# The last experts and their capped gate in one block, with the expert results kept in SBUF

## What was changed

`experts_block` and the capped half of `gate_block` become one block, `capped_experts_block`, in which TensorE runs the experts while VectorE finds the gates. ScalarE copies each expert's result from PSUM to SBUF (Y, all eight experts). When the gates are known, VectorE makes the scaled sums from Y, first for tokens 0 to 511 and then for the rest, starting from the residual, and each half is stored as soon as it is done. TensorE transposes the candidates after up(1) and the kept marks before down(7). The router, the constant 0 to 7 and the experts' weights are loaded at the start of the self attention's block. In both gates the one-hots are made by two operations over all tiles with broadcast operands in place of one for each tile and rank; the first gate also issues its difference before it looks up the indices and multiplies the one-hots by the weights in two operations. The store block is gone.

```diff
-def gate_block(nc, tag, A, T, xT, gate_w, comb, cap):
+def gate_block(nc, tag, A, T, xT, gate_w, comb):
...
-                last = nc.vector.max(top[:, i, :], score[:, i, :])
+                last = nc.vector.max(top[:, i, :], L[:, i, :])
             chain.link(last)
+            nc.vector.tensor_tensor(dif[:], top[:, :, 1], top[:, :, 0], ALU.subtract).then_inc(dif_ready, 1)
             for i in range(NT):
-                last = nc.vector.max_index(idx[:, i, :], top[:, i, :], score[:, i, :])
+                last = nc.vector.max_index(idx[:, i, :], top[:, i, :], L[:, i, :])
             chain.link(last)
             chain.link(nc.vector.tensor_copy(idf[:], idx[:]))
-            if cap:
-                chain.link(nc.vector.tensor_copy(w[:], top[:, :, 0:2]))
-            else:
-                nc.vector.tensor_tensor(dif[:], top[:, :, 1], top[:, :, 0], ALU.subtract).then_inc(dif_ready, 1)
-                dve.wait_ge(ex_ready, 1)
-                chain.link(nc.vector.tensor_scalar(den[:], ex[:], 1.0, None, ALU.add))
-                chain.link(nc.vector.reciprocal(w[:, :, 0], den[:]))
-                chain.link(nc.vector.tensor_tensor(w[:, :, 1], ex[:], w[:, :, 0], ALU.mult))
-            for i in range(NT):
-                for s in range(2):
-                    last = nc.vector.tensor_scalar(one[:, s, i, :], iota[:], idf[:, i, s:s + 1], w[:, i, s:s + 1],
-                                                   ALU.is_equal, ALU.mult)
+            last = pick_experts(nc, one, iota, idf)
             chain.link(last)
...
+            dve.wait_ge(ex_ready, 1)
+            chain.link(nc.vector.tensor_scalar(den[:], ex[:], 1.0, None, ALU.add))
+            chain.link(nc.vector.reciprocal(w[:, :, 0], den[:]))
+            chain.link(nc.vector.tensor_tensor(w[:, :, 1], ex[:], w[:, :, 0], ALU.mult))
+            for k in range(2):
+                last = nc.vector.tensor_tensor(one[:, k], one[:, k], w[:, :, k].unsqueeze(2).broadcast_to([P, NT, E]), ALU.mult)
+            chain.link(last)
+            nc.vector.tensor_tensor(comb[:], one[:, 0, :, :], one[:, 1, :, :], ALU.add)
     m.close()
+
+
+def pick_experts(nc, one, iota, idf):
+
+
+    for k in range(2):
+        last = nc.vector.tensor_tensor(one[:, k], iota[:].unsqueeze(1).broadcast_to([P, NT, 8]),
+                                       idf[:, :, k].unsqueeze(2).broadcast_to([P, NT, 8]), ALU.is_equal)
+    return last
...
-def experts_block(nc, tag, A, T, xT, comb, w1, w2, F, func, out, base, factor, add):
+def capped_experts_block(nc, A, T, xT, base, add, out):
...
+    Y = m.sb(f"{tag}_Y", [P, E, NT, D])
...
         @block.sync
         def _(sp):
-            for e in range(E):
-                sp.dma_start(W1[:, e, :], w1[e]).then_inc(loaded[e], 16)
-                sp.dma_start(W2[:, e, :, :], w2[e].rearrange("(c p) n -> p c n", p=P)).then_inc(loaded[e], 16)
+            for b in range(2):
+                sp.wait_ge(res_ready, b + 1)
+                sp.dma_start(T["out"][0, b * HALF:(b + 1) * HALF, :].rearrange("(i p) d -> p i d", p=P),
+                             out[:, 4 * b:4 * b + 4, :]).then_inc(stored, 16)
+            sp.wait_ge(stored, 32)
 
         @block.tensor
         def _(pe):
@@ -1237,15 +1221,18 @@
                 pe.wait_ge(acted, C * (e + 1))
                 for b in range(2):
                     if e >= 1:
-                        pe.wait_ge(added, 2 * (e - 1) + b + 1)
+                        pe.wait_ge(y_kept, 2 * (e - 1) + b + 1)
                     for i in range(4 * b, 4 * b + 4):
                         for c in range(C):
                             last = nc.tensor.matmul(yp[:, b, i - 4 * b, :], hT[:, e % 2, c, i * P:(i + 1) * P],
                                                     W2[:, e, c, :], start=(c == 0), stop=(c == C - 1))
                     last.then_inc(downed, 1)
 
+            pe.wait_ge(T["moe_loaded"], 16 * (2 * E + 2))
+            for i in range(NT):
+                last = nc.tensor.matmul(lp[:, i, :], xT[:, i * P:(i + 1) * P], gw[:], start=True, stop=True)
+            last.then_inc(logits, 1)
             for e in range(E):
-                pe.wait_ge(loaded[e], 32)
                 for c in range(C):
                     n = e * C + c
                     if n >= 2:
@@ -1254,44 +1241,92 @@
                         last = nc.tensor.matmul(hp[:, n % 2, hf, :], W1[:, e, c * P:(c + 1) * P],
                                                 xT[:, hf * HALF:(hf + 1) * HALF], start=True, stop=True)
                     last.then_inc(upped, 1)
+                if e == 1:
+                    pe.wait_ge(cand_ready, 1)
+                    for i in range(NT):
+                        last = nc.tensor.transpose(cp[0:E, i // 4, i % 4 * P:(i % 4 + 1) * P], cand[:, i, :], T["ident"][:])
+                    last.then_inc(candT, 1)
                 if e >= 1:
                     down(e - 1)
+            pe.wait_ge(kept_ready, 1)
+            for i in range(NT):
+                last = nc.tensor.transpose(bp[:, i, :], kept[:, i * P:(i + 1) * P], T["ident"][0:E, 0:E])
+            last.then_inc(keptT, 1)
             down(E - 1)
 
         @block.scalar
         def _(act):
+            def keep_y(e):
+                for b in range(2):
+                    act.wait_ge(downed, 2 * e + b + 1)
+                    nc.scalar.activation(Y[:, e, 4 * b:4 * b + 4, :], yp[:, b, :, :], ACT.Copy).then_inc(y_kept, 1)
+
+            act.wait_ge(dif_ready, 1)
+            nc.scalar.activation(pr[:], sh[:], ACT.Exp).then_inc(ex_ready, 1)
             for e in range(E):
                 for c in range(C):
                     n = e * C + c
                     act.wait_ge(upped, n + 1)
                     if e >= 2:
                         act.wait_ge(downed, 2 * (e - 1))
-                    nc.scalar.activation(hT[:, e % 2, c, :], hp[:, n % 2, :, :].rearrange("p a q -> p (a q)"), func).then_inc(acted, 1)
+                    nc.scalar.activation(hT[:, e % 2, c, :], hp[:, n % 2, :, :].rearrange("p a q -> p (a q)"),
+                                         ACT.Relu).then_inc(acted, 1)
+                if e >= 1:
+                    keep_y(e - 1)
+            keep_y(E - 1)
 
         @block.vector
         def _(dve):
             chain = Chain(dve, own)
+            dve.wait_ge(logits, 1)
+            chain.link(nc.vector.tensor_copy(L[:], lp[:]))
+            chain.link(nc.vector.tensor_reduce(dif[:], L[:], AX.X, ALU.max))
+            nc.vector.tensor_tensor(sh[:], L[:], dif[:].unsqueeze(2).broadcast_to([P, NT, E]),
+                                    ALU.subtract).then_inc(dif_ready, 1)
+            dve.wait_ge(ex_ready, 1)
+            chain.link(nc.vector.tensor_reduce(den[:], pr[:], AX.X, ALU.add))
+            chain.link(nc.vector.reciprocal(rden[:], den[:]))
+            chain.link(nc.vector.tensor_tensor(sh[:], pr[:], rden[:].unsqueeze(2).broadcast_to([P, NT, E]), ALU.mult))
+            for i in range(NT):
+                last = nc.vector.max(top[:, i, :], sh[:, i, :])
+            chain.link(last)
+            for i in range(NT):
+                last = nc.vector.max_index(idx[:, i, :], top[:, i, :], sh[:, i, :])
+            chain.link(last)
+            chain.link(nc.vector.tensor_copy(idf[:], idx[:]))
+            chain.link(pick_experts(nc, one, iota, idf))
+            nc.vector.tensor_tensor(hot[:], one[:, 0, :, :], one[:, 1, :, :], ALU.add)
+            for k in range(2):
+                last = nc.vector.tensor_tensor(onew[:, k], one[:, k], top[:, :, k].unsqueeze(2).broadcast_to([P, NT, E]), ALU.mult)
+            chain.link(last)
+            chain.link(nc.vector.tensor_tensor(G[:], onew[:, 0, :, :], onew[:, 1, :, :], ALU.add))
+
+            nc.vector.scalar_tensor_tensor(out=cand[:], in0=hot[:], scalar=-1.0, in1=G[:], op0=ALU.add,
+                                           op1=ALU.add).then_inc(cand_ready, 1)
+            dve.wait_ge(candT, 1)
+            chain.link(nc.vector.tensor_copy(ranks[:, 0, :], cp[0:E, :, :].rearrange("p a q -> p (a q)")))
+
+            for r in range(MOE_CAP // 8):
+                chain.link(nc.vector.max(best[:, r % 2, :], ranks[:, r % 2, :]))
+                chain.link(nc.vector.match_replace(ranks[:, (r + 1) % 2, :], best[:, r % 2, :], ranks[:, r % 2, :], -2.0))
+            nc.vector.tensor_scalar(kept[:], ranks[:, (MOE_CAP // 8) % 2, :], -2.0, None, ALU.is_equal).then_inc(kept_ready, 1)
+            dve.wait_ge(keptT, 1)
+            chain.link(nc.vector.tensor_tensor(comb[:], G[:], bp[:], ALU.mult))
             k = 0
-            for e in range(E):
-                for b in range(2):
-                    dve.wait_ge(downed, 2 * e + b + 1)
-                    if k >= 2:
-                        dve.wait_ge(added, k - 1)
+            for b in range(2):
+                for e in range(E):
+                    dve.wait_ge(y_kept, 2 * e + b + 1)
+                    if e >= 1:
+                        dve.wait_ge(added, k)
                     for i in range(4 * b, 4 * b + 4):
```

(125 more changed lines are left out.)

## The program it belongs to

```python
# layer 1's second half, x: 1024 tokens of 128 numbers
x = x + tanh(g_ffn[1]) * L1_ffn(layernorm(x))      # whose last step is y = y + moe(rmsnorm(y, g2))

CAP = ceil(512 * 2 * 1.25 / 8)                     # 160 tokens for each of 8 experts
def _moe(x, w_router, w1, w2):
    xf = x.reshape(t, d)
    probs = softmax(xf @ w_router, axis=-1)
    g, eidx = top_k(probs, 2)                      # two experts for each token
    fg, fe = g.reshape(t * 2), eidx.reshape(t * 2)
    masked = where(fe[None, :] == arange(E)[:, None], fg[None, :], -inf)
    vals, idx = top_k(masked, CAP)                 # each expert keeps its 160 highest gates
    gates = where(isfinite(vals), vals, 0.0)
    xe = xf[tok_of[idx]]
    h = relu(einsum('ecd,edf->ecf', xe, w1))       # 128 -> 256
    ye = einsum('ecf,efd->ecd', h, w2) * gates[..., None]
    return zeros_like(xf).at[tok].add(ye)
```

## The kernel as it stood

| | |
|---|---|
| Time, median of 3 runs | 3072.34 us (3069.78 to 3073.29) |
| Profiled execution: time, span | 3076.0 us, 3073.9 us |
| Busy over the span: PE, DVE, ACT | 84%, 75%, 52% |
| rms2's transposed output complete; block of the last gate begins (its first DMA issue) | 2927.7 us; 2928.45 us |
| One-hots of the first gate, 16 operations | 1236.40 to 1239.59 us |
| Self attention: first load issued; first shift store issued; first score | 2684.62; 2700.09; 2709.99 us |
| Self attention, 2700 to 2850 us: PE busy, granted clock | 142.06 us, 0.63 |
| 2955 to 3000 us: PE busy, granted clock | 0.00 us, 0.50 |
| Last operation of VectorE ends; store issued | 3067.87 us; 3069.09 us |

### Profiler output for the unedited kernel

How to read it: one execution, slowest core, us unless ns; L and a number is a source line. 1 busy time by engine, 2 the same in 40 slices (tenths; PEclk the granted TensorE clock), 3 DMA queues, 4 the chain that set the end, 5 groups by cost and what they waited for, 6 DMA issues and landing times. The chain is left out here.

```text
span 3073.9 us, 38967 instructions
## 1 busy us (share of the span) xinstructions
PE 2586.8 (84%) x15252; PEld 906.6 (29%) x15252; DVE 2293.7 (75%) x3010; ACT 1593.1 (52%) x1749; POOL 73.5 (2%) x115
## 2 busy tenths in 40 slices
PE   5588888888888986889999999999999995199707
PEld 4111111111111112563343333334333332122205
DVE  4899999999999901536798998999899864265283
ACT  3867777777777794224444444444444452133302
POOL 3000000000000000001000000000000000000000
PEclk7579999999999998899999999999999997566858
DMA  7300000000000001103100000000000001200001
GB/s 164 108 1 1 1 1 1 1 1 1 1 1 1 1 1 42 55 1 111 61 1 1 26 23 4 22 26 1 4 22 27 4 4 37 67 1 1 10 0 35
DMA packets 42109, 67.08 MB, mean 22 GB/s; under 512 B 8135, under 2 KB 29618, under 8 KB 40424
## 3 DMA queue, kind: packets, MB, share of 16 engines
q1 hardware_dynamic: 38536, 49.24, 5.2%
q0 software_dynamic: 2816, 14.03, 1.6%
q10 hardware_dynamic: 576, 1.33, 0.2%
HBM read 44.55 MB, written 19.95 MB: 21 GB/s over the span
## 5 line engine op out<-in xcount | busy, mean ns | idle before, releaser
L812 ACT ACTIVATE probs<-bank 128x1024 f32<-128x1024 f32 (+1 forms) x816 | 788.1, 1021 | 232.2 <-PE bank L678 231.3
L778 DVE TENSOR_REDUCE cmax<-bank 128x1 f32<-128x493 f32 (+1 forms) x973 | 844.0, 920 | 63.0 <-PE bank L666 39.1
L1723 ACT ACTIVATE probs<-scores,pen 128x1024 f32<-128x1024 f32 (+1 forms) x408 | 454.6, 1114 | 519.6 <-PE scores L1538 491.8
L1633 DVE TENSOR_REDUCE cmax<-maxps 128x2 f32<-128x986 f32 (+1 forms) x563 | 497.9, 907 | 44.7 <-PE maxps L1518 43.2
L1652 DVE TENSOR_TENSOR sums<-sums,probs 128x1024 f32<-128x1024 f32 (+1 forms) x400 | 485.7, 1214 | 53.5 <-ACT probs L1723 51.0
L666 PE MATMUL bank<-K,Q 50*128 50x493 bf16 x1456 | 385.1, 384 | 87.4 <-DVE cmax L778 76.1
L1553 PE MATMUL scores<-probs,Vs 128*64 128x512 f32 (+1 forms) x1632 | 450.3, 631 | 1.2 <-ACT probs L1723 1.2
L690 PE MATMUL bank<-probs,V 128*9 128x512 f32 (+1 forms) x3264 | 435.1, 605 | 6.6 <-ACT Oraw L791 6.0
L678 PE MATMUL bank<-Q,K 50*128 50x512 bf16 (+1 forms) x1632 | 358.0, 386 | 11.3 <-ACT probs L812 8.2
L666 PEld LDWEIGHTS bank<-K,Q 50*128 50x128 bf16 x1456 | 94.4, 93 | 571.8 <-DVE cmax L778 548.8
L1535 PE MATMUL scores<-qH,kH 64*128 64x512 f32 x816 | 236.4, 541 | 2.7 <-DMA shift<-negmT 2.7
(11 more groups left out here) (273 smaller groups left out, 2163.6 us busy)
## 6 DMA issues: line engine op xcount, KB each, us to landing
v_dram<-probs SPq DMA_DIRECT2D x12, 768.0 KB, 3.9
K<-k_parts_dram SPq DMA_DIRECT2D x36, 200.1 KB
Vs<-v_dram POOLq DMA_DIRECT2D x3, 1664.0 KB, 6.9
Vs<-v_dram POOLq DMA_DIRECT2D x3, 1600.0 KB, 6.5
e_w<-in_L_ffn_w SPq DMA_DIRECT2D x16, 256.0 KB, 5.5
ctx_sb<-in_ctx SPq DMA_DIRECT2D x1, 2400.0 KB
ctx_sb<-in_ctx SPq DMA_DIRECT2D x12, 192.0 KB, 6.8
k_parts_dram<-k_parts SPq DMA_DIRECT2D x6, 384.0 KB, 9.0
```

The source lines that it names most:

```text
L778: nc.vector.tensor_reduce(cmax[:, u % 2, n:n + w], mp[:, bank_of(k):bank_of(k) + w, 0:MW], AX.X, ALU.max).then_inc(maxed, 1)
L812: nc.scalar.activation(probs[0:kn, T0 % 2, 2 * b:2 * b + 2, :], sp2[0:kn, n % 2, :, :], ACT.Exp, scale=scale).then_inc(probs_ready, 1)
L1633: nc.vector.tensor_reduce(cmax[:, u % 2, n:n + w], mp[:, b:b + w, 0:MW], AX.X, ALU.max).then_inc(maxed, 1)
L1723: nc.scalar.activation(probs[0:kn, T0 % PROBS, :, :], sp2[0:kn, T0 % 2, :, :], ACT.Exp, bias=T["pen"][0:kn, 1, t:t + 1], scale=scale).then ...
```

## Expected

Ranking (53.1 us) was taken to bound the overlapped stretch, ending at 2996; gates, additions, final halves and store led to 3018.5 on the old clock. Less 2.6 us at the first gate: span 3016, forecast 3015 us, range 3005 to 3024.

## Measured

New time over old: 0.9834, so faster.

| | before | after |
|---|---|---|
| Time, median | 3071.06 us (3065.68 to 3073.29) | 3020.36 us (3016.52 to 3029.13) |
| Profiled execution: time, span | 3076.0, 3073.9 us | 3016.52, 3014.7 us |
| First operation of the last norm, to the end of the span | 154.1 us | 102.6 us |
| First norm of layer 0's feed-forward, to its sum in `x` starting | 153.3 us | 151.4 us |
| Self attention: first matmul to the last norm | 233.2 us | 231.6 us |

The ratio is 0.9834, 95% interval 0.9812 to 0.9856: faster by 51 us or 1.7%, with 44 to 58 us in the interval. It was forecast at 3015 us, and the two profiled executions lie further apart than the medians. The third row tells what the change makes of the last norm, gate and experts, 51.5 us, since it leaves out what came before.

What follows compares the result with a forecast made beforehand.

Steps and rivals of the forecast that it cites:

- the main mechanism: Ranking on VectorE and experts on TensorE, run one after the other before, go side by side; about the shorter stretch vanishes.
- the tail: After the gates: sixteen groups of four scaled additions at 0.95 us, 15.2 us, and two final halves, 1.4 us.
- the ranking would set the end: Last block: ranking takes 53.1 us to 2996; TensorE is done near 2988 and idles 7 to 8 us.
- the candidates' transposes would stand behind the first two up-projections: On TensorE after the logits: they wait 8.90 us of up-projections, start near 2941, and ranking starts near 2943.
- The last store: End of the kernel: storing the last half takes 4.5 us, from 3014 to 3018.5.
- The first gate: Earlier gate: loses 2.6 us of one-hots and of waiting for its exponential.
- Loads early: Self attention's start: some 8 us of load issue fit into 15 us before the first shift store; nothing charged.
- ScalarE's copies under TensorE: During the experts: copies of their results, some 0.6 us each beside 1.02 us activations, fit under TensorE's work.
- The way to slower: TensorE's clock stays at 0.50 in self attention (+37 us) and experts (+42), ending near 3094; slower had chance 0.02.

## Looking back

### Why the prediction was right, and where it was off

The forecast was 3015 us, 58 us less of span than before, faster with a chance of 0.97. Measured were 3020.36 against 3071.06 us, ratio 0.9834 (0.9812 to 0.9856). The direction, the range and the main mechanism held; one term of the sum, the tail, was sized too small.

That the profiled span, 3014.7 us, came within 1.3 us of the 3016 of the sum is luck. The last stretch was 3.9 us longer than forecast, and the norm that opens it started 7.7 us earlier than before, of which the forecast had 2.6.

**The cause of the gain: the ranking of the gates and the experts run side by side.** Before, VectorE ranked for 53 us with TensorE idle, and TensorE then ran the experts for 58 us. Keeping each expert's unscaled result in SBUF makes the experts independent of the gates. From the start of the last norm to the end the kernel took 154.1 us before and 102.6 after. With nothing undone but the overlap (both transposes of the gate ahead of the first expert) it took 149.7 us. So the overlap is worth 47.1 of the 51.5 us, or 45.5 if the first two up-projections had taken the same time in both (they took 10.08 and 8.52 us).

The two profiles add up in the same way. The experts' 58.1 us left the path, the ranking started 6.1 us sooner (21.5 us after the norm's start, before 27.6), 4.2 us between the gates and the first up-projection, mostly a wait for the weights, are gone, and the end of the block and the store are 0.9 us shorter. Against that, the sums and results behind the last expert took 3.7 us before, and those behind the gates take 21.5 now, 17.8 more.

**That the ranking would set the end, with TensorE 7 to 8 us ahead.** Right. In the changed kernel TensorE sat idle for 7.59 us until the kept marks came. With half of the ranking left out, 25.6 us of VectorE's work, the same stretch took 95.9 us, only 6.7 less, because VectorE then waited 18.69 us for TensorE. In that run the first two up-projections took 1.6 us longer; without that the gain would have been some 8 us, what TensorE had in hand. The two sides are nearly even.

**That the candidates' transposes would stand behind the first two up-projections, and the ranking start 23 us after the norm.** The order was right, and the time holds within its scatter: ranking started 21.5 us after the norm in the changed kernel's profile, but 23.2 and 23.1 us in the two profiles of kernels with the same work up to there (half of the ranking left out; the halves alternating in the sums). The difference is the first two up-projections, 8.52 us against 10.16 and 10.12, with TensorE's granted clock over their first 9 us at 0.83 against 0.66 and 0.66. All three ran the logits right before, so this doesn't explain it, and the cause stays open. The transposes took 1.04 us at full clock; in the kernel before, after 10.49 us of idle time and at 0.50, 1.87 us.

**The tail: sixteen groups of four scaled additions at 0.95 us and two half results, 16.6 us.** This is the term that failed. It took 21.5 us (2988.08 to 3009.60), 4.9 more. I had estimated the additions from SBUF to be faster than those from PSUM, which took 1.14 us a group in the kernel before; no row gave the 0.95. They are not faster: one takes 346 ns from SBUF and 344 from PSUM. And each group reads the sum that the group right before it wrote, so it waits for its end. With the halves of the tokens alternating, and so no such wait, the same 64 additions took 16.9 us, 1.05 a group against 1.24. Of the miss, 0.19 us a group, 3.0 us in all, is the order of the sums, and 0.10 us a group, 1.6 us, the speed of the additions. The 0.3 us that are left hold a pause of 0.41 us at 3002.30, which the chain calls issue, and small differences either way. From the first addition to the end of the span the alternating order was 3.2 us shorter (23.5 against 26.6). From the norm it was only 1.6 us shorter (101.0), because the first two up-projections, not changed by it, took 10.12 us in that run against 8.52.

One addition lasts 346 ns, and they start 0.264 us apart when none waits for the one before (16.9 us over 64). A wait takes away that head start, 0.08 us, and adds the 0.09 to 0.10 us between two groups that the chain of waits shows as issue and VectorE's queue; together they are the 0.19 us within rounding. The Trainium skill, VectorE: DVE Perf Modes, section The DRAIN you can't avoid, says that an instruction that isn't held back starts earlier than the pipe's emptying, and the trace agrees. The same section reports eight copies at 13.88 us with a semaphore after each and with one after the last only, so that the semaphore costs nothing extra there; for these additions a wait for the group right before cost 0.19 us, and the measurement decides.

**The last store, 4.5 us.** It took 5.1 us, from 3009.60 to 3014.7. Ranking 1.6 us earlier, tail 4.9 and store 0.6 us longer make 3.9 us, which is the difference between the 98.7 us that the forecast's sum gives from the last norm to the end and the measured 102.6.

**The first gate, 2.6 us less.** From the norm before it to its last operation it took 20.45 us before and 17.64 after, 2.8 less. By the end of that layer's experts 1.9 us were left in the profile of the changed kernel.

**Loads early, at no cost to the self attention.** The trace bears it out as far as it can be seen. The sixteen weight loads, the router and the constant were issued from 2679.04 to 2687.82 us, 8.8 us, and the first shift store 15.35 us after the block's first load, against 15.47 before. The block's stretch to the last norm took 233.2 us before and 231.6 after. It took 228.2 us with the loads put back, and between 225.9 and 233.2 us in three other profiles of kernels with early loads. So it varies by 7 us where nothing of it was changed, and a cost of the loads can't be seen in it. Early loading itself is worth 3.0 us. With the loads back in the last block the logits waited for the constants and started 3.0 us later, and the last stretch took 106.4 us, 3.8 more; the other 0.8 are up-projections and a store that were not changed.

**ScalarE's copies under TensorE.** Right. A copy took 0.60 us, and an expert's down- and up-projection came every 7.0 us on TensorE in the changed kernel (2933.40, 2940.41, 2947.41) as in the kernel before.

**The way to slower, by a clock kept at 0.50 in the self attention and the experts.** It did not come. The granted clock was 0.66 from 2700 to 2850 us (0.63 before) and 1.00 while the experts ran, from 2931 to 2955:

```profile
2700.00:2850.00 150.00, 142.77 (x772) 40.44 (x771) 87.84 (x176) 59.68 (x75) 0.00 (x0) 0.66 0.00 1
...
2931.00:2945.00 14.00, 14.00 (x87) 10.39 (x86) 11.13 (x13) 6.48 (x8) 0.00 (x0) 1.00 0.00 1
```

These are rows of the changed kernel by stretches: the stretch, then the busy time of TensorE, its weight loads, VectorE, ScalarE and GpSimd, then the granted clock, the DMA share and GB/s.

The span shrank by 59.2 us in the two profiles and the time by 50.7 in the medians. The changed stretches of these profiles account for 51.5 and 2 to 3 us, which is already more than the medians' 50.7, so profile and medians agree only within a few us. The rest of the 59.2 is drift ahead of them, of which the cause was not tested: the last norm started 7.7 us earlier in the changed kernel's profile, of which 1.9 had come by the end of the first experts, and its four timed executions spread over 12.6 us.

### What to carry to other kernels

Where a slow selection and the work that it weighs run one after the other, keep the unweighted results and weigh them at the end. The path is then the longer of the two sides and the whole weighing; here the experts' 58.1 us left it, and the part behind grew from 3.7 to 21.5 us. Price that new tail by the start-to-start distance of its operations in the trace of before, at its own operand sizes, and add a wait wherever a group reads what the last one wrote. Two sides that end within 8 us of each other leave little to win on either alone; here half of the ranking, 25.6 us of work, was worth 6.7 us. Before a difference of 1 or 2 us is put down to an edit, compare the rows that it did not touch: here the first two up-projections alone went from 8.5 to 10.2 us between profiles.

### What the runs showed of the hardware

TensorE's clock fell in the 7.59 us in which it waited for the ranking: granted 1.00 from 2955 to 2979 us, 0.66 from 2979 to 2987 and 0.65 from 2987 to 2994. A granted 1.00 is 2.4 GHz and 0.50 is 1.2 GHz, so the last two are means over both levels:

```profile
2955.00:2979.00 24.00, 24.00 (x149) 18.24 (x147) 23.35 (x29) 10.97 (x14) 0.00 (x0) 1.00 0.00 1
2979.00:2987.00 8.00, 0.41 (x4) 0.24 (x3) 7.50 (x10) 0.60 (x1) 0.00 (x0) 0.66 0.00 0
2987.00:2994.00 7.00, 6.52 (x40) 6.30 (x39) 5.72 (x21) 1.04 (x2) 0.00 (x0) 0.65 0.00 0
```

The last down-projection took 5.80 us, against 3.73 for the ones before the wait and 3.84 where no wait came (half the ranking). The Trainium skill, TensorE: Matmul & The Clock Gate, section Why this matters for your kernels, warns that idle gaps between bursts of matmuls bring the slow clock back, and the trace agrees. The slow down-projection cost nothing: the last expert's second half was in SBUF at 2994.16, and the additions came to the last expert only at 2996.78. The transposes of the kept marks right before it stand on the path, and the low clock cost some 0.4 us there: they took 1.02 us, against 0.66 where no wait came.

The clock did not come back at the same point in every run. The first two up-projections run right behind the logits in four of the profiles, and took 8.52, 8.91, 10.12 and 10.16 us. In the last of them the granted clock stood at 0.50 to 0.51 until 2930 us and at 1.00 from there; in the changed kernel's profile, whose up-projections started 0.36 us later, it was at 1.00 from 2928. What sets the point no run here separates.

An addition of 128 by 128 with two tensors from SBUF took as long (346 ns) as with one of them from PSUM (344 ns), so moving an operand to SBUF bought no speed.
